# A graph attention layer: order of the setup's small steps, and when the first groups of x are loaded

## The edit

VectorE adds the biases after two loads of terms instead of after both row tables; the first row table is read after four loads, the second after six, and the other steps are moved by one to three loads. TensorE has its own constants for the turns of the rows (after loads 8 and 13). Groups 1, 2, 8 and 9 of x, whose places in X the ring of edge attributes doesn't use, are loaded ahead of the wait for the edge terms; groups 0 and 3 are loaded behind batch 0's gathered terms, 4 to 7 later. The gathers of terms are moved up by one and two gathers of x.

```diff
+X_EARLY = (1, 2, 8, 9)
-WEIGHTS_AT, LOCATE_AT, FIRST_AT, FIRST_COPY_AT, REST_AT, REST_COPY_AT, PARTS_AT = 2, 3, 8, 10, 13, 15, 17
-CHECK_AT, FLAG_AT, SCORES_AT = 19, 21, 21
+WEIGHTS_AT, BEFORE_LOCATE, LOCATE_AT, FIRST_AT, FIRST_COPY_AT, REST_AT, REST_COPY_AT = 2, 4, 6, 9, 12, 15, 18
+PARTS_AT, FIRST_TURN, REST_TURN = 19, 8, 13
+CHECK_AT, FLAG_AT, SCORES_AT = 20, 22, 21
-CWIN_AT, CW_AT, GATHERED_BEFORE = 28, 32, 40
+CWIN_AT, CW_AT, GATHERED_BEFORE = 27, 30, 40
...
+            sp.wait_ge(s_srcidx, 2)
+            for q in X_EARLY:
+                load(q)
             sp.wait_ge(s_cready, 5)
             sp.dma_start(c_lin[:, CFIRST * EC:EC * P].rearrange("a (p e) -> p (a e)", e=EC),
                          c_out[CFIRST:P, :]).then_inc(s_cstore, 16)
             sp.wait_ge(s_cont_w, 16)
+            sp.wait_ge(s_cwin0, 16)
             load(0)
-            load(1)
-            load(2)
+            load(3)
             sp.wait_ge(s_cw, 16 * TB)
             sp.dma_start(cwin_dram[:, :].rearrange("(k p) e -> p k e", p=TR), cw[0:TR, :, :])\
                 .then_inc(s_cwin, 16)
-            load(3)
+            load(4)
             sp.wait_ge(s_cwin, 16)
             for at, rows in batch_rows(cwin_dram, 1):
                 sp.dma_start(at(cwin), rows).then_inc(s_cwin2, 16)
-            load(4)
-            for q in range(5, XSLOTS):
+            for q in (5, 6, 7):
                 load(q)
...
-            edge_terms(range(WEIGHTS_AT + 1, FIRST_COPY_AT - 1))
+            edge_terms(range(WEIGHTS_AT + 1, FIRST_TURN))
...
-            edge_terms(range(FIRST_COPY_AT - 1, REST_COPY_AT - 1))
+            edge_terms(range(FIRST_TURN, REST_TURN))
...
-            edge_terms(range(REST_COPY_AT - 1, FLAG_AT))
+            edge_terms(range(REST_TURN, FLAG_AT))
...
-            edge_terms(range(0, 1))
-            locate(0)
-            edge_terms(range(1, LOCATE_AT))
-            locate(1)
+            edge_terms(range(0, 2))
             dve.wait_ge(s_wload, 64)
             dve.tensor_tensor(bne[:, :], bn_c[:, :], be_c[:, :], ALU.add).then_inc(s_attn, 1)
+            edge_terms(range(2, BEFORE_LOCATE))
+            locate(0)
+            edge_terms(range(BEFORE_LOCATE, LOCATE_AT))
+            locate(1)
```

## The program it belongs to

```python
h = x @ Wn.T + bn
e = edge_attr @ We.T + be
a = leaky_relu(sum((h[src] + e) * attn, -1), 0.01)
a = exp(a - segment_max(a, dst)[dst])
a = a / (segment_sum(a, dst)[dst] + 1e-16)
out = x + relu(segment_sum(h[src] * a[:, None], dst))
return (out - mean(out)) / sqrt(var(out) + 1e-5)     # over the 256 features
```

## The kernel as it stood

| what | before |
| --- | --- |
| time, median of three runs (lowest, highest) | 650.86 us (649.75, 651.03) |
| the profiled execution, and its span | 650.36 us, 648.6 us |
| busy: TensorE, VectorE, ScalarE, GpSimd | 591.5, 587.1, 499.9, 439.2 us |
| VectorE busy from 46 to 66 us | 19.90 of 20 us, DMA share 0.64 |
| VectorE busy from 66 to 82 us | 6.49 of 16 us, DMA shares 0.76 and 0.50 |
| last load of the edge attributes' queue issued (bn_all) | 52.36 us |
| store of the terms issued; then x groups 0, 1, 2 | 66.91 us; from 67.31 us |
| gather of batch 0's terms starts on GpSimd | 73.62 us |
| TensorE's granted clock | 1.00 in each stretch to 600 us |

### One profiled run, no edit

How to read it: one execution, slowest core, us unless ns; L and a number is a source line. 1 busy time by engine, 2 the same in 40 slices (tenths; PEclk the granted TensorE clock), 3 DMA queues, 4 the chain that set the end, 5 groups by cost and what they waited for, 6 DMA issues and landing times.

```text
span 648.6 us, 12909 instructions
## 1 busy us (share of the span) xinstructions
PE 591.5 (91%) x3402; PEld 532.2 (82%) x3402; DVE 587.1 (91%) x2491; ACT 499.9 (77%) x1143; POOL 439.2 (68%) x403
## 2 busy tenths in 40 slices
PE   3789289999999999999999999999999999999990
PEld 2677177889989888899899989999999999999990
DVE  3799499999999999999999999999999999889872
ACT  5532045679989788899899989989998998998762
POOL 4577577878887888778788778867877741125332
PEclk9999999999999999999999999999999999999996
DMA  7886665158778778788788878787777776669633
GB/s 241 294 279 195 145 187 171 53 173 260 238 229 255 231 234 255 214 240 255 234 245 242 257 214 254 236 251 249 243 230 247 238 233 191 188 190 323 208 129 122
DMA packets 127969, 143.89 MB, mean 222 GB/s; under 512 B 14028, under 2 KB 116437, under 8 KB 127895
## 3 DMA queue, kind: packets, MB, share of 16 engines
q1 hardware_dynamic: 111430, 116.24, 57.1%
q0 software_dynamic: 15632, 26.45, 14.5%
q10 hardware_dynamic: 832, 0.35, 0.2%
HBM read 106.73 MB, written 51.63 MB: 244 GB/s over the span
## 4 chain that ended last, share of the span: by engine, by line
PE 56%; DVE 30%; issue 5%; POOL 3%; DMA 3%; ACT 1%; POOLq 0%; DVEq 0%; ACTq 0%
PE R L1082 35%; PE A L1072 17%; DVE junk L1177 6%; DVE X L1456 6%; DVE stats L1462 5%; DVE M L1420 4%; DVE X L1164 2%; PE pC L1037 2%; DVE ea_own L1164 1%; POOL G L754 1%; POOL rstd L779 1%; DMA rows_i<-in_dst,row_i 1%; DMA G<-in_x,srcidx 1%; DMA c_lin<-c_out 1%; PE R L988 1%
## 5 line engine op out<-in xcount | busy, mean ns | idle before, releaser
L1082 PE MATMUL R<-WT,AT 128*128 128x256 f32 x1564 | 401.8, 384 | 6.1 <-ACT AT L906 4.6
L754 POOL DMA_INDIRECT G<-in_x,srcidx x313 | 328.6, 1050 | 98.0 <-issue 80.2
L1082 PEld LDWEIGHTS R<-WT,AT 128*128 128x128 f32 x1564 | 275.4, 190 | 35.4 <-ACT AT L906 8.2
L1072 PE MATMUL A<-M,G 128*128 128x160 f32 x1252 | 222.2, 300 | 0.7 <-DVE M L1420 0.7
L1072 PEld LDWEIGHTS A<-M,G 128*128 128x128 f32 x1252 | 204.8, 191 | 16.9 <-DVE M L1420 0.8
L915 ACT ACTIVATE R<-bn_all,has_col 128x256 f32<-128x256 f32 x391 | 186.9, 479 | 35.8 <-DVE X L1456 34.1
L921 ACT ACTIVATE X<-X,nmr,rstd 128x256 f32<-128x256 f32 x358 | 210.1, 588 | 4.9 <-DVE nmr L1497 4.9
L1456 DVE SCALAR_TENSOR_TENSOR X<-R,X 128x256 f32<-128x256 f32 x391 | 159.9, 409 | 17.2 <-PE R L1082 16.1
L906 ACT COPY AT<-A 128x320 f32<-128x320 f32 x313 | 131.2, 419 | 44.3 <-PE A L1072 32.9
L1462 DVE BATCH_NORM_STATS2 stats<-X 128x6 f32<-128x256 f32 x391 | 160.3, 410 | 0.0
L779 POOL TENSOR_TENSOR rstd<-var_e,power 128x16 f32<-128x16 f32 (+3 forms) x29 | 75.8, 2615 | 79.3 <-DVE var_e L1491 79.0
(11 more groups left out here) (146 smaller groups left out, 270.1 us busy)
## 6 DMA issues: line engine op xcount, KB each, us to landing
X<-in_x SPq DMA_DIRECT2D x97, 512.0 KB, 5.5
out<-X SPq DMA_DIRECT2D x97, 512.0 KB, 3.7
X<-in_edge_attr SPq DMA_DIRECT2D x21, 320.0 KB, 4.8
ea_own<-in_edge_attr SPq DMA_DIRECT2D x18, 320.0 KB, 4.4
G<-in_x,srcidx POOLq DMA_INDIRECT x313, 4.0
X<-in_L_gnn_Wn SPq DMA_DIRECT2D x1, 256.0 KB
X<-in_x SPq DMA_DIRECT2D x1, 256.0 KB, 3.7
out<-X SPq DMA_DIRECT2D x1, 256.0 KB, 3.9
```

Source lines behind the costliest of these rows:

```text
L754: pool.indirect_dma_start(G[:, g % RG, :], None, x, bass.IndirectOffsetOnAxis(ap=srcidx[:, g:g + 1], axis=0), bounds_check=N - 1, oob_is_e ...
L1072: mm = pe.matmul(A[g % 2][:, c * SPAN:(c + 1) * SPAN], G[:, g % RG, c * P:(c + 1) * P], M[:, g % MR, :], start=True, stop=True)
L1082: mm = pe.matmul(projected(t), AT[:, c, at:at + P], WT[:, c, :], start=False, stop=(c == KC - 1), skip_group_check=True)
```

## A guess before measuring

Throughput bounds the kernel from about 100 us on, so only an earlier main loop counts: edge terms 3.5 us, store 2 to 3, gather 1 to 2, of which 6 are carried: 650.9 - 6 = 645 us, 8 in 10 between 641 and 650.

## Timing with the edit

New time over old: 0.9907, so faster.

The kernel after took 644.31 us (median of four runs, 643.59 to 645.82) against 650.67 us (649.75 to 651.03): a ratio of 0.9907, 95% interval 0.9891 to 0.9923. The profiled execution has a span of 642.3 us, 6.3 us less than before.

A forecast was written before the change was run, and what follows sets the result against it.

The forecast's parts named there:

- the foreseen lead: Main loop to the kernel's end: the sooner start was to carry 6 us to the end, 650.9 to 645 us.
- the setup's edge terms end 3.5 us sooner: Setup: three more loads of terms fill VectorE's 5.0 us row-table wait, most of its 2.8 us index wait goes; 3.5 us.
- VectorE's waits for the windows: Setup: some of the time gained on the edge terms was to return as a wait for the second windows; no size.
- the store of the terms gets 2 to 3 us shorter: Batch 0's terms to memory: with three x groups held back, the 5.90 us store loses 2 to 3 us.
- the gather of batch 0's terms lands 1 to 2 us sooner: Batch 0's terms read back: with x groups held back, VectorE's 7.3 us stand for the gather loses 1 to 2 us.
- 6 us of this reach the end: After batch 0's start: part is lost along GpSimd's gathers, 6 us kept to the end; 645 us.
- one fewer is done ahead of the terms: GpSimd's gathers: one gather fewer done before the terms, a reason the sooner start is not kept whole; no separate size.
- The way feared to the other side: Around 52 to 62 us: early x groups delay last edge loads and gathers; gain lost, 3 us added, 654 us; slower 0.08.

## Afterwards

### Why the prediction came out right, and which of its steps did not

The predicted 645 us was met (644.31), but two parts of it were off by about the same amount in opposite directions: 3.4 us of the foreseen lead were lost on the way (6 against 2.6), and 3.7 us that it had no term for came in at the end. That the total came out right is luck.

The main cause of the measured 6.4 us is the new order of VectorE's and TensorE's small steps in the setup: alone, it took the kernel from 650.73 to 645.89 us, 4.8 us of the gain. The rest is the places of the gathers of edge terms: alone, they gave 2.3 us (648.18 us). In that kernel's trace, GpSimd's last drain (the instruction with which each engine ends) took 5.13 us in place of 9.37 and no longer held the end, which is worth 3.7 us, while the tiles ran 2.5 us late; the other 1.1 us lie between the traced execution, the slowest of four, and the median. The new order of the loads of x gave nothing: alone it took 651.52 us, 0.8 us more than before. The three sum to 6.3 us (4.8 + 2.3 - 0.8); each has an uncertainty of about 1 us. Put on top of each other they say the same: the new order of the loads added to that of the setup took 646.90 us, 1.0 us more than without it, which is not clear of noise, and the places added to both took 644.31 and 643.47, 2.6 and 3.4 us less. The new setup order with the new places and the old loads was not run.

- Step: the setup's edge terms end 3.5 us sooner, because the idle time for the row tables is filled and TensorE turns the rows in time. Right: 4.1 us (the store of the terms was issued at 62.83 us instead of 66.91). VectorE's waits for the row tables and the first turned indices fell from 5.0 and 2.8 us to 2.8 and none, and VectorE's waits for the windows rose from 1.2 to 2.5 us, as foreseen.
- Step: the store of the terms gets 2 to 3 us shorter when no loads of x follow it. Wrong: it took 6.61 us instead of 5.90. Over eleven traces it took 5.3 to 6.1 us with loads of x behind it and 4.6 to 6.6 without; the loads were not what it waited for. That they were queued behind it was taken for the reason without a row that showed it.
- Step: the gather of batch 0's terms lands 1 to 2 us sooner. Right in kind, more in size: 2.3 us from its start to its landing instead of 5.2, and the softmax started 6.2 us sooner in all.
- Step: 6 us of this reach the end, as what follows is bounded by throughput. Wrong, and this is the step that failed most: only 2.6 us reached the last tile, 2.5 in a second trace. The main loop can't run ahead of GpSimd's gathers, each about 1.3 us from the next, and these gained only 2.2 us (at the gather of the 37th span, which the ninth tile follows); VectorE waited 4.4 and 2.8 us for them where it had waited 1.0 us in the whole execution before. The prediction saw the gathers in the chain of waits, and that one fewer is done ahead of the terms, and took off too little: by its own figures they could gain only 4.2 to 5.2 us (3.5 for the edge terms, 2 to 3 for the store, less 1.3 for that gather). With the store no shorter, batch 0's gather of terms started 3.4 us sooner, and 2.1 were left. It also passed over that the three gathers of terms now lie within a group of four that VectorE waits for as one. That the gathers set it was shown both ways: with the setup's order alone the gather of the 37th span and the ninth tile both came 4.2 us sooner, and with three more gathers put into GpSimd's wait for the store, the lead was 5.4 us at that gather and 4.7 at the ninth and the last tile.
- Missing: the end of the kernel. The prediction had no term for it. Before, GpSimd's last drain held the end 3.8 us beyond the sync queue's (648.4 against 644.6 us). The change shortened it by moving the three gathers from after 32 gathers of x to after 30. After 30 gathers it took 5.13 us in four traces of four, after 32 it took 9.37 to 9.38 in seven of seven, whatever the rest was. Why a drain some 560 us later depends on this place was not found; GpSimd's instructions are the same in number in all these kernels.
- The way feared to the other side, early loads of x delaying the last edge loads, didn't come about: in the trace after, the terms' store was issued at 62.83 us, with the setup's order alone and no early loads at 63.15.

### What to carry to other kernels

When a start is moved, follow one unit of work through both traces (here the adding of each tile) and note its lead at the front, in the middle and at the end: a total can be right while the lead that was argued for is lost, and another is found behind the last unit. A start that is moved is worth only what the next supply moves with it, here the engine that issues the gathers; filling that engine's wait with gathers that it owes anyway brought 4.7 us to the tiles in place of 2.6, though the time stayed at 645.01 us as the last drain was long again. And the stretch from the last store to the end of the span has to be read too, since an engine that has long finished its work may still hold the end.

### What the runs showed of the hardware

GpSimd's last drain has two lengths, 5.13 and 9.37 us, each repeated to within 0.01 us over eleven traces (four and seven), and which of them a kernel has followed from the place of three indirect DMAs among the others hundreds of microseconds earlier. The long one held the end of the kernel before by 3.8 us. The small store of terms (25 kB, the one that GpSimd waits for) took 4.6 to 6.6 us whether 1.5 MB of loads followed it on the other queue or not, while the gather read back right after took 3.8 to 5.3 us with such loads in flight and 2.1 to 2.3 without.
